# Two attention layers with routed experts on one core: maxima and queries ahead of the softmax sums in the order of ScalarE and VectorE

## The chip, the cores and the metric

One core of a Trainium2 chip runs the whole program in one launch. The metric is the device time of one execution in microseconds (us). Five engines work side by side, each in its own order: TensorE (PE in the profile; PEld are its weight loads), VectorE (DVE), ScalarE (ACT), GpSimd (POOL) and SyncE (SP), which starts most of the transfers. They wait for one another by semaphores.

## The reference

Two layers, each with a cross attention (2 x 1024 tokens of 256 values against 154 rows of context, 16 heads of 16) and a feed-forward part with experts:

```python
x = x + _L0_xattn_ref(_layernorm(x), ctx, ...)   # softmax(q k / sqrt(16)) v, then Wo
x = x + _L0_ffn_ref(_layernorm(x), ...)          # 9 experts, top 2 by a sigmoid gate, silu(x w1) * (x w3) w2
x = x + _L1_xattn_ref(_layernorm(x), ctx, ...)   # the same with a causal mask
x = x + _L1_ffn_ref(_layernorm(x), ...)          # 8 experts, given indices and weights, gelu
```

## The kernel before, in words

The 2048 tokens are 16 tiles of 128 rows, and two tiles make a unit, so each attention layer has 8 units. The attention is a software pipeline: a loop over slots k (line 831 on TensorE, 1093 on ScalarE, 1468 on VectorE, 546 on GpSimd) in which each engine works on several units at different stages, by an order written out by hand. In slot k the names mean:

- f = unit k+2: statistics, rstd1_of, shift1 and scale1 (line 984) normalise the input.
- n = unit k+1: norm_turned and xnT_out turn it, queries (line 680) projects tile 0 and tile 1, q_bias (line 1327, VectorE) adds the bias, q_high (line 999, ScalarE) and q_low (line 481, GpSimd) split it in a high and a low part, q_turned (through line 597) and qT_out (line 1008) turn it. In slot 7 and later there is no n.
- a = unit k: 16 score products (scores, line 703), eight for each tile and two heads in each. peak (line 1342) takes the maximum of each on VectorE; in the masked units 0 and 4 of layer 1 a masking addition (line 1339) comes ahead of each peak. high and low_of (lines 1351, 1355) split the maxima. Scores use two PSUM banks in turn, so scores i+2 waits for peak i.
- e = unit k-1: maxima_turned (through line 597) turns the maxima into PSUM bank bT, m_out (line 1015, ScalarE, two copies) puts them beside the queries, scores_turned (lines 735 to 742) computes ten pairs of transposed scores with the maxima taken off, and exponent (line 1024) takes the exponential of each.
- p = unit k-2: weigh (lines 759 and 765) multiplies with the values. Its half 0 fills the columns of the sums and its half 1 those of the values, and only half 1 signals, once for each half of the heads (pv_mm). sums_ln and sums_out (lines 1031 and 1036, ScalarE) turn a half's sums into reciprocals, as exp(-ln), and normalise (line 1362, VectorE) multiplies the half by them. output (line 776) projects, residual (line 1368) adds.
- r = unit k-3, only in layer 0: norm2_turned (through line 597), x2T_out (line 1060), gates (line 795), and on VectorE gate, best, where, number, choose, count and so on give each token's experts and its place. GpSimd scatters the rows to the experts (line 492), after q_low in its order. add_bo (line 466) and, in layer 1, the gather of the expert results for the next units (line 475) stand behind the scatter. combine (line 1302, VectorE, near the start of the slot) reads the gathered rows.

TensorE's order in a slot: scores 0, 1, norm_turned, scores 2, weigh half 0, scores 3, maxima_turned, scores 4, queries tile 0, weigh half 1, scores 5, norm2_turned, queries tile 1, scores 6, scores_turned 0, scores 7, gates, q_turned, then scores and scores_turned in turn with output and q_turned between.

Two small rules tie these together. All transposes share bank bT: each waits until the copy that reads the previous one is done (turn_free), so norm2_turned waits for m_out. The products in bank bD share in the same way (out_free): queries of tile 1 waits for q_bias of tile 0, gates waits for q_bias of tile 1. Slots in which p and e are both there are 2 to 8.

Of the kernel before, what the change touches and what calls it, by code (L numbers as in the profile page):

```python
# [99 lines left out]
def program(nc, x, ctxt, pack0, pack1, w13, w2, gate, gbias, u1, u2, eidx, ewts, fbias, out):  # L100
    with ExitStack() as ctx:
# [173 lines left out]
        def unit_at(k, lag):  # L275

            return k - lag if 0 <= k - lag < NU else None
# [11 lines left out]
        def routed(L, u):  # L289
            return L == 0 or u is not None and u < UB  # L290
# [675 lines left out]
        def _(ac):  # L966
            a = nc.scalar

            def attention(L):
# [68 lines left out]
                def rstd2_of(u):  # L1038
                    U = NU * L + u
                    ac.wait_ge(s["var2"], 2 * U + 2)  # L1040
                    a.activation(rstd2[:], mv2[:, :, 1], ACT.Ln, bias=eps[:, 0:1]).then_inc(s["ln2"], 1)
                    ac.wait_ge(s["ln2"], U + 1)
                    a.activation(rstd2[:], rstd2[:], ACT.Exp, scale=-0.5).then_inc(s["rstd2s"], 1)

                def scale2(u):
                    U = NU * L + u
                    ac.wait_ge(s["nmr2s"], U + 1)
                    if U >= 2:

                        ac.wait_ge(s[f"scattered{U % 2}"], 64 * (U // 2))  # L1050
                        ac.wait_ge(s["x2T_mm"], min(U - 1, NU))
                    for x in range(UT):
                        a.activation(xn2[:, U % 2, x], X[:, UT * u + x], ACT.Identity, bias=nmr2[:, x:x + 1],
                                     scale=rstd2[:, x:x + 1]).then_inc(s["xn2s"], 1)
# [38 lines left out]
                for k in range(FIRST + 1, LAST):  # L1093
                    f, n, e, p = (unit_at(k, lag) for lag in (-2, -1, 1, 2))
                    r = unit_at(k, 3) if L == 0 else None
                    if k < 0:
                        n = None

                    def on(u, step, *more):
                        if u is not None:  # L1100
                            step(u, *more)

                    on(n, xnT_out)
                    on(f, rstd1_of)
                    on(f, scale1)
                    on(p, sums_ln, 0)
                    on(p, sums_out, 0)
                    on(e, m_out)
                    on(n, q_high, 0)
                    on(p, sums_ln, 1)  # L1110
                    on(p, sums_out, 1)
                    on(r, x2T_out)
                    on(n, q_high, 1)
                    on(e, exponent, 0)
                    on(n, qT_out, 0, 0)
                    on(e, exponent, 1)
                    on(e, exponent, 2)
                    on(n, qT_out, 0, 1)
                    on(e, exponent, 3)
                    on(e, exponent, 4)  # L1120
                    on(n, qT_out, 1, 0)
                    on(e, exponent, 5)
                    on(e, exponent, 6)
                    on(n, qT_out, 1, 1)
                    on(e, exponent, 7)
                    on(e, exponent, 8)
                    if p is not None and routed(L, p):
                        rstd2_of(p)
                    on(e, exponent, 9)
                    if p is not None and routed(L, p):  # L1130
                        scale2(p)
# [40 lines left out]

            ac.wait_ge(s["consts"], CONSTS)
            attention(0)
            ffn(0)
            attention(1)
            ffn(1)


        @block.vector  # L1180
        def _(dv):
# [79 lines left out]
            def attention(L):  # L1261
# [206 lines left out]
                for k in range(FIRST + 1, LAST):  # L1468
                    f, n, a, p = (unit_at(k, lag) for lag in (-2, -1, 0, 2))
                    r = unit_at(k, 3) if L == 0 else None  # L1470
                    if k < 0:
                        n = None
                    norm2 = p if p is not None and routed(L, p) else None

                    def on(u, step, *more):
                        if u is not None:
                            step(u, *more)

                    on(a, peak, 0)
                    if L == 1:  # L1480
                        on(f, combine)
                    on(f, stats1, 0)
                    on(a, peak, 1)
                    on(f, stats1, 1)
                    on(a, peak, 2)
                    on(f, aggr1)
                    on(f, shift1)
                    on(a, peak, 3)
                    on(p, normalise, 0)
                    on(a, peak, 4)  # L1490
                    on(n, q_bias, 0)
                    on(a, peak, 5)
                    on(p, normalise, 1)
                    on(n, q_bias, 1)
                    on(a, peak, 6)
                    on(a, peak, 7)
                    on(a, high, 0)
                    on(r, gate)
                    on(a, low_of, 0)
                    on(a, peak, 8)  # L1500
                    on(r, best)
                    on(a, peak, 9)
                    on(r, where)
                    on(p, residual, 0)
                    on(a, peak, 10)
                    on(r, number)
                    on(norm2, stats2_of, 0)
                    on(a, peak, 11)
                    on(r, choose)
                    on(p, residual, 1)  # L1510
                    on(a, peak, 12)
                    on(r, count)
                    on(norm2, stats2_of, 1)
                    on(a, peak, 13)
                    on(r, add_up, 0)
                    on(norm2, aggr2)
                    on(r, add_up, 1)
                    on(a, peak, 14)
                    on(a, peak, 15)
                    on(a, high, 1)  # L1520
                    on(r, place)
                    on(norm2, shift2)
                    on(a, low_of, 1)
                    on(r, ranks)
                    on(r, rows_at)
# [35 lines left out]
            dv.wait_ge(s["consts"], CONSTS)  # L1561
            route1()
            attention(0)

            dv.wait_ge(s["cnt_mm"], 1)
# [10 lines left out]
            go(v.tensor_tensor(w[:], w[:], wsum[:].unsqueeze(2).broadcast_to((P, NT, 2)), ALU.mult))  # L1576
            ffn(0)
            attention(1)
            ffn(1)
            dv.wait_ge(s["fb_added"], UB)  # L1580
# [64 lines left out]
```

## Time and profile before

| | us |
|---|---|
| median of 3 runs | 1051.92 (1045.35 to 1053.11) |
| the profiled execution, its own time | 1043.82 |
| span of the profiled execution, first to last instruction | 1042.2 |
| TensorE busy | 871.3 (84%) |
| ScalarE busy | 367.5 (35%) |
| VectorE busy | 354.8 (34%) |
| GpSimd busy | 196.8 (19%) |

The attention of layer 0 lies between about 48 and 240 us, its experts to about 600 us, the attention of layer 1 to about 842 us, its experts to the end. Busy shares are averages over these four stages. In a timeline a row gives start, length, engine, line, operation, what is written and read, how many instructions, and in brackets how long the engine was idle before it and what ended that.

### The profile page before, as it was taken

To read this page: it belongs to the slowest core of one execution; us is meant where nothing else is said; L and a number is where in the kernel's file an instruction comes from. 1 tells how busy PE (TensorE), PEld (TensorE's weight loads), DVE (VectorE), ACT (ScalarE), POOL (GpSimd) and SP (SyncE) were. 2 spreads that over 40 slices of the span, in tenths; PEclk is the share of its full clock that TensorE was granted. 3 is DMA by queue.
4 is the path that set the end of the run, shared out by engine and by line. 5 is a ranking of instruction groups with operands and counts; after the bars stand their busy time and mean duration, and the time that the engine had idled before them with its cause. 6 is when DMAs were issued, how large, how long until landed. Compare 5 with 4: busy or idle time off the path is not lost. (4 is left out here: it accounts for less than half of the span.)

```text
span 1042.2 us, 18723 instructions
## 1 busy us (share of the span) xinstructions
PE 871.3 (84%) x6606; PEld 726.0 (70%) x6607; DVE 354.8 (34%) x1022; ACT 367.5 (35%) x748; POOL 196.8 (19%) x270
## 2 busy tenths in 40 slices
PE   6688889872999999999999645887887779999970
PEld 3355666652899999999999333665575469999970
DVE  5365666424312112121122427665655100000002
ACT  2466776541121111111212141775564511222210
POOL 3121132222000000000000623233332000000015
PEclk9599999885899999999999855899998989999995
DMA  9300000014565665665655212201100165655513
GB/s 303 154 1 1 2 31 32 27 36 156 205 245 207 223 233 203 233 221 206 238 210 192 81 56 82 96 25 38 41 32 11 62 252 196 203 197 169 183 61 121
DMA packets 33757, 137.24 MB, mean 132 GB/s; under 512 B 5952, under 2 KB 17344, under 8 KB 24096
## 3 DMA queue, kind: packets, MB, share of 16 engines
q1 hardware_dynamic: 26064, 115.57, 31.2%
q0 software_dynamic: 7632, 20.85, 5.9%
q8 instruction: 39, 0.64, 0.3%
q14 instruction: 22, 0.18, 0.1%
HBM read 117.52 MB, written 18.87 MB: 131 GB/s over the span
## 5 line engine op out<-in xcount | busy, mean ns | idle before, releaser
L916 PE MATMUL bank<-xtT,arena 128*128 128x128 f32 x2496 | 292.2, 277 | 0.0
L916 PEld LDWEIGHTS bank<-xtT,arena 128*128 128x128 f32 x2496 | 287.2, 194 | 0.1
L925 PE MATMUL bank<-arena,hidT 128*128 (+1 forms) x848 | 193.8, 380 | 1.4 <-DVE xy L1544 1.4
L925 PEld LDWEIGHTS bank<-arena,hidT 128*128 128x128 f32 x848 | 156.3, 190 | 21.0 <-issue 2.2
L569 POOL DMA_DIRECT2D ffn<-xy x63 | 34.2, 542 | 515.0 <-DVE xy L1544 515.0
L703 PE MATMUL bank<-fast 96*128 96x308 f32 x256 | 95.3, 386 | 36.0 <-DVE nmax L1342 35.0
L1342 DVE TENSOR_REDUCE nmax<-bank 128x2 f32<-128x308 f32 x224 | 102.0, 470 | 36.8 <-PE bank L703 35.3
L1544 DVE COPY xy<-bank 128x256 f32<-128x256 f32 x63 | 26.8, 425 | 233.5 <-PE bank L925 233.5
L597 PE MATMUL bank<-ident,arena 128*96 128x128 f32 (+2 forms) x384 | 73.0, 304 | 29.7 <-ACT fast L1015 11.0
L1024 ACT ACTIVATE arena<-bank 128x512 f32<-128x512 f32 x160 | 90.5, 598 | 20.3 <-PE bank L735 15.3
L703 PEld LDWEIGHTS bank<-fast 96*128 96x128 f32 x256 | 51.9, 207 | 60.0 <-DVE nmax L1342 36.9
L1143 ACT COPY xtT<-bank 128x256 f32<-128x256 f32 x63 | 23.5, 372 | 173.2 <-PE bank L597 173.2
L597 PEld LDWEIGHTS bank<-ident,arena 128*96 128x96 f32 (+2 forms) x384 | 47.7, 141 | 51.1 <-issue 28.5
L1533 DVE TENSOR_TENSOR hidT<-arena,bank 128x512 f32<-128x512 f32 x40 | 27.5, 687 | 139.3 <-PE bank L916 139.2
L735 PE MATMUL bank<-fast 128*128 128x256 f32 x256 | 63.3, 329 | 5.3 <-ACT arena L1024 4.2
L481 POOL TENSOR_TENSOR arena<-hidT,arena 128x256 fp32r<-128x256 f32 x32 | 23.3, 728 | 201.7 <-ACT arena L999 201.6
L1008 ACT CAST fast<-bank 96x512 fp32r<-96x512 f32 x64 | 37.4, 584 | 42.0 <-PE bank L597 41.9
L735 PEld LDWEIGHTS bank<-fast 128*128 128x128 f32 x256 | 45.1, 207 | 10.1 <-ACT arena L1024 6.4
L680 PE MATMUL bank<-pack,hidT 128*128 128x256 f32 x128 | 43.6, 473 | 9.8 <-DVE hidT L1327 8.3
L1160 ACT ACTIVATE hidT<-bank 128x512 f32<-128x512 f32 x46 | 27.5, 597 | 63.3 <-PE bank L916 63.3
L1152 ACT ACTIVATE arena<-bank 128x128 f32<-128x128 f32 x40 | 11.1, 278 | 101.1 <-PE bank L916 101.1
L1150 ACT ACTIVATE arena<-bank 128x512 f32<-128x512 f32 x40 | 23.9, 597 | 59.6 <-PE bank L916 59.6
(179 smaller groups left out, 961.6 us busy)
## 6 DMA issues: line engine op xcount, KB each, us to landing
arena<-in_w SPq DMA_DIRECT2D x40, 1408.0 KB, 6.1
arena<-in_u SPq DMA_DIRECT2D x31, 1024.0 KB, 4.8
xy<-rows SPq DMA_DIRECT2D x63, 128.0 KB, 5.0
ffn<-xy POOLq DMA_DIRECT2D x63, 128.0 KB, 3.6
arena<-in_w SPq DMA_DIRECT2D x9, 768.0 KB, 9.3
rows<-xtT SPq DMA_DIRECT2D x17, 128.0 KB, 4.4
pack<-in_pack SPq DMA_DIRECT2D x2, 1024.0 KB, 7.0
X<-in_x SPq DMA_DIRECT2D x1, 1792.0 KB, 8.0
```

Of the source, the lines that this page charges most:

```text
L569: gp.dma_start(ys[L][bass.ds(i * P, P), :], yt[:, u, :]).then_inc(s[f"yt_out{u}"], 16)
L597: return t.transpose(dst, src, ident[0:n, 0:n])
L680: m = t.matmul(bD[:, 0:D], xnT[:, k, x * P:(x + 1) * P], wq[:, k, :], start=k == 0, stop=k == KC - 1)
L703: t.matmul(bS[n % 2][:, 0:HP * C], qT[0:PK, U % 3, j, x * P:(x + 1) * P], kblk[0:PK, u // UB, j].rearrange("p h c -> p (h c)"), start=True ...
L735: i = t.matmul(dst, kblk[:, b, m, k, 0:P], qT[:, U % 3, m, :], start=True, stop=not more)
L916: m = t.matmul(dst, w[:, k, n * P:(n + 1) * P], xtT[:, u, k, :], start=k == 0, stop=k == KC - 1)
L925: m = t.matmul(mY[:, 0:D], hidT[:, u, c * P:(c + 1) * P], arena[:, bass.ds(e * SW[L] + c * D, D)], start=c == 0, stop=c == nk - 1)
L1008: a.copy(qT[0:PK, U % 3, 4 * half:4 * half + 4, x * P:(x + 1) * P], bT[0:PK].rearrange("p (j n) -> p j n", j=4)).then_inc(s["qT_cp"], 1)
L1024: a.activation(probs[:, m], bE[(ME * U + m) % 2][:], ACT.Exp).then_inc(s["exped"], 1)
L1160: a.activation(hidT[:, u, j * 4 * P:(j + 1) * 4 * P], mG[3 * u + j][:], ACT.Gelu).then_inc(s["acted"], 1)
L1342: inc(v.tensor_reduce(nmax[:, x, HP * j:HP * (j + 1)], src, AX.X, ALU.max, negate=True), "maxed")
L1533: inc(v.tensor_tensor(hidT[:, u, 0:4 * P], acts[:, 0:4 * P], mG[3 * u + 1][:], ALU.mult), "hided")
```

## The change

Two orders within a slot. On ScalarE m_out and the first q_high stand ahead of both sums_ln and sums_out. On VectorE both q_bias stand ahead of the first normalise, together with peaks 4 and 5; peak 6 stands between the two normalises.

```diff
@@ ScalarE, slot of attention @@
                     on(f, scale1)
+                    on(e, m_out)
+                    on(n, q_high, 0)
                     on(p, sums_ln, 0)
                     on(p, sums_out, 0)
-                    on(e, m_out)
-                    on(n, q_high, 0)
                     on(p, sums_ln, 1)
                     on(p, sums_out, 1)
                     on(r, x2T_out)
@@ VectorE, slot of attention @@
                     on(a, peak, 3)
+                    on(n, q_bias, 0)
+                    on(a, peak, 4)
+                    on(a, peak, 5)
+                    on(n, q_bias, 1)
                     on(p, normalise, 0)
-                    on(a, peak, 4)
-                    on(n, q_bias, 0)
-                    on(a, peak, 5)
+                    on(a, peak, 6)
                     on(p, normalise, 1)
-                    on(n, q_bias, 1)
-                    on(a, peak, 6)
                     on(a, peak, 7)
                     on(a, high, 0)
```

## Rows read from the trace of the kernel before

**Rows 1.** The page, 40 equal slices of 26 us: TensorE's granted clock, in tenths.

```profile
PEclk9599999885899999999999855899998989999995
```

**Rows 2.** Busy time by slot: stretch, length, PE, PEld, DVE, ACT, POOL, clock, DMA.

```profile
140.47:162.59 22.12, 19.58 (x191) 14.55 (x190) 14.12 (x53) 15.93 (x33) 6.61 (x7) 1.00 0.08 26
765.66:789.11 23.45, 18.00 (x171) 12.50 (x170) 13.18 (x26) 12.79 (x24) 10.30 (x10) 0.95 0.07 23
```

**Rows 3.** Waits, 100 to 240 us: who waited for whom, us, times, longest.

```profile
PE bank L597 <- ACT fast L1015: 11.0, 6, 2.1
```

**Rows 4.** Timeline of slot 5 of layer 0, from 143 us.

```profile
143.17 0.38 PE L597 MATMUL bank<-ident,arena 128*128 128x128 f32 x2
...
145.09 1.93 PE L765 MATMUL bank<-arena 128*32 128x256 f32 x32
146.22 0.39 ACT L1031 ACTIVATE arena<-bank 128x256 f32<-128x256 f32 x1 [2.69 <-PE bank L765]
...
147.08 1.92 ACT L1015 CAST fast<-bank 32x1024 fp32r<-32x1024 f32 x2
...
149.14 0.63 PE L597 MATMUL bank<-ident,arena 128*128 128x128 f32 x4 [1.78 <-ACT fast L1015]
...
149.60 1.03 PE L680 MATMUL bank<-pack,hidT 128*128 128x256 f32 x4
...
150.40 0.57 ACT L1060 COPY hidT<-bank 128x512 f32<-128x512 f32 x1
...
150.87 0.41 DVE L1327 SCALAR_TENSOR_TENSOR hidT<-bank,pack 128x256 f32<-128x256 f32 x1
151.20 0.85 DVE L1342 TENSOR_REDUCE nmax<-bank 128x2 f32<-128x308 f32 x2
151.32 0.62 ACT L999 CAST arena<-hidT 128x512 fp32r<-128x512 f32 x1 [0.35 <-DVE hidT L1327]
...
151.43 1.03 PE L795 MATMUL bank<-gw,hidT 128*128 128x9 f32 x8 [0.28 <-DVE hidT L1327]
151.84 0.59 ACT L1024 ACTIVATE arena<-bank 128x512 f32<-128x512 f32 x1
152.01 0.73 POOL L481 TENSOR_TENSOR arena<-hidT,arena 128x256 fp32r<-128x256 f32 x1 [1.57 <-ACT arena L999]
152.09 0.68 DVE L1351 CAST arena<-nmax 128x16 fp32r<-128x16 f32 x1
...
153.54 1.03 PE L776 MATMUL bank<-pack,arena 128*128 128x256 f32 x4
...
160.90 0.17 DVE L1351 CAST arena<-nmax 128x16 fp32r<-128x16 f32 x1
```

**Rows 5.** Timeline of slot 6 of layer 1, from 773 us.

```profile
773.47 1.13 PE L680 MATMUL bank<-pack,hidT 128*128 128x256 f32 x4 [0.93 <-DVE hidT L1327]
...
776.06 0.41 DVE L1327 SCALAR_TENSOR_TENSOR hidT<-bank,pack 128x256 f32<-128x256 f32 x1
...
777.03 0.59 ACT L1024 ACTIVATE arena<-bank 128x512 f32<-128x512 f32 x1
```

**Rows 6.** Waits, 620 to 860 us.

```profile
DVE X L1302 <- DMA xy<-ffn,yp: 14.8, 3, 8.3
...
PE bank L680 <- DVE hidT L1327: 5.8, 7, 1.4
```

**Rows 7.** Timeline of slot 9 of layer 0, the last with sums, from 228 us.

```profile
228.67 0.38 ACT L1031 ACTIVATE arena<-bank 128x256 f32<-128x256 f32 x1 [3.27 <-PE bank L765]
...
229.53 0.39 ACT L1031 ACTIVATE arena<-bank 128x256 f32<-128x256 f32 x1
...
230.40 0.43 DVE L1362 TENSOR_TENSOR arena<-bank,arena 128x256 f32<-128x256 f32 x1 [0.44 <-ACT arena L1036]
```

**Rows 8.** Busy time of slot 4 of layer 1, the masked one, columns as in rows 2.

```profile
712.01:740.77 28.76, 21.44 (x175) 14.45 (x175) 19.61 (x55) 15.53 (x32) 11.01 (x12) 0.91 0.13 39
```

**Rows 9.** Timeline of slot 7 of layer 0: the gate products.

```profile
193.37 1.87 PE L795 MATMUL bank<-gw,hidT 128*128 128x9 f32 x8
```

## The prediction
> **What bounds the kernel now.** I read the page first: its slices give where TensorE's clock is whole, and the attention stages are the stretches 75 to 240 us and 668 to 842 us [rows 1]. The edit touches nothing outside them. Next the engine sums for single slots: a full slot of layer 0 lasts 22.12 us with TensorE busy for 19.58 and ScalarE for 15.93; a slot of layer 1 lasts 23.45 us with 18.00 and 12.79 [rows 2]. So TensorE is the bound of a slot, at about nine tenths, and what can be won is the stalls between its instructions. The waits of layer 0 then name one stall: the transposes of line 597 wait for ScalarE's line 1015 (m_out) six times, 11.0 us in all [rows 3]. The timeline of one slot shows how it comes about [rows 4]. TensorE turns the maxima at 143.17 to 143.55, and m_out could start then; but it stands behind sums_ln and sums_out of half 0. These wait for the value half of weigh (line 765, 145.09 to 147.02), so sums_ln starts at 146.22, and m_out runs 147.08 to 149.00. norm2_turned, which needs the bank that m_out empties, starts at 149.14 after 1.78 us of idle TensorE. Behind it the second projection of queries, q_bias at 150.87, q_high at 151.32, gates at 151.43 and exponent 0 at 151.84 all follow.
>
> In layer 1 there is no norm2_turned, and the same cause bites elsewhere: q_bias of tile 0 stands on VectorE behind normalise 0 and peak 4, so the second projection waits for it, 0.93 us in the slot shown [rows 5] and 5.8 us over seven waits [rows 6]. q_bias of tile 1 then stands behind normalise 1, hence behind m_out, q_high 0 and the second sums, and comes at 776.06 although its product was done at 774.60.
>
> **The change part by part.** No instruction is added or removed; the steps of two engines run in another order, and only those that hold both a unit p (sums, normalise) and a unit e (maxima) can change: slots 2 to 8 of each layer, 14 in all.
>
> *ScalarE, full slot of layer 0.* m_out may start once the maxima are turned and scale1 is done, near 143.6, and ends 1.92 us later, 145.5, under weigh, where ScalarE idled 2.69 us before 146.22 [rows 4]. q_high of tile 0 needs q_bias 0, which now comes directly after peak 3, when the first projection ends near 144.6; it runs at 145.5 to 146.1, still before the first sums are due. The two sums pairs then stand side by side. The last slot of layer 0 shows that case: sums_ln at 228.67 and 229.53, normalise 1 at 230.40 [rows 7]. So both pairs take 1.73 us, and the second ends near 146.22 + 1.73 = 147.95.
>
> *TensorE, same slot.* norm2_turned loses its 1.78 us and starts at 147.36; the projection ends at 148.85 (it started at 149.60 and lasts 1.03, so 150.63, less 1.78). *VectorE:* q_bias 1 starts at 148.90 in place of 150.87, as normalise 1 and the second sums no longer stand before it. x2T_out is free to run at 147.95 (150.40 before). So q_high 1, gates, q_turned and exponent 0 come 150.87 - 148.90 = 1.97 us earlier. What then is late next: normalise 0, peak 6, normalise 1 and peak 7 go in that order after q_bias 1, 0.42 + 0.42 + 0.42 + 0.42 us, and end near 151.0 against 152.05 before. scores 8, which needs peak 6, stands behind gates (149.46 to 150.5) and four transposes, and finds it done near 150.2. output, the reader of the normalised values, ran at 153.54 and now wants them near 151.6; they are there at 150.6. I take 2.0 us per slot for the four full slots 3 to 6.
>
> *Slots 7 and 8 of layer 0* have no queries. There m_out's 1.92 us simply goes from between the two sums pairs, and the six waits of [rows 3] count both slots. I take 1.8 us each. *Slot 2* has queries and no norm2_turned, as in layer 1: 2.2 us. Layer 0: 2.2 + 4 x 2.0 + 2 x 1.8 = 13.8 us.
>
> *Layer 1.* In the slot of [rows 5] the projection starts 0.93 us earlier, at 772.54, and lasts the 1.03 us of its twin; q_bias 1 comes at 773.6 in place of 776.06, 2.4 us earlier, and exponent 0 (777.03) with it unless TensorE is late. TensorE must do the projection, two scores, one turned pair, the transposes of q and another pair first, about 2.7 us, and reaches the pair that needs exponent 0 near 775.3; exponent 0 ends near 775.2. So 2.2 us for slots 2, 3, 5 and 6. Slot 4 is masked: each peak is two instructions and VectorE is busy for 19.61 us [rows 8]; only peak 4, one wait and the order of two peaks are won, and I take 1.6 us. Slots 7 and 8: 1.8 each. Layer 1: 8.8 + 1.6 + 3.6 = 14.0 us.
>
> Bounds of this. From above: all of TensorE's idle time in a slot, 22.12 - 19.58 = 2.5 in layer 0 and 5.4 in layer 1 [rows 2], so at most 7 x 2.5 + 7 x 5.4 = 55 us. From below: if the tail of the slot were tied to something that doesn't shift, nothing would be left, and if peaks 6 and 7 came later than the scores want them, a loss of up to the four VectorE instructions of 0.42 us, 1.7 us per slot, 24 us in all. The value taken, 27.8 us, is nearest to the rows of the stalls themselves (11.0 plus 5.8 us, and on ScalarE 1.97 and 2.4 per slot).
>
> *GpSimd.* q_low 1 follows q_high 1, and behind it in its queue stand scatter, add_bo and, in layer 1, the gathers for the next slot. All of these move forward with it. The gathers matter: VectorE waited 14.8 us in three waits for them [rows 6]. Their chain hangs on q_low, which shifts by as much as the slot shortens, so I leave those waits as they are. If the gathers did not shift, two slots would give their 2.2 back, 4.4 us. A second effect: the 0.68 us cast at 152.09 lasts as long as q_low 1 (152.01) and the same cast is 0.17 us elsewhere; now q_low 1 runs near 150.0, beside normalise and the peaks, and the cast is free.
>
> The Trainium skill (SBUF — State Buffer, section on the shared port pair) says that a VectorE operation with two SBUF inputs, or a copy in a fast mode, and a GpSimd operation shut each other out for a whole instruction. The trace agrees for the cast (0.68 against 0.17 us). By that rule the operations that now come beside q_low, normalise and the peaks, have a PSUM input and are not held, and the sum would be as it stands; if it held normalise too, each of the ten slots with queries would win 0.7 us less, and the sum would be 20.8 us.
>
> **The sum.** Profiled execution: 1043.82 us (span 1042.2). Less 27.8: 1016.0. That execution lies 8.1 us under the median of the runs, 1051.92, from which the same sum gives 1024.1; those runs spread over 1045.35 to 1053.11. I name the middle, 1020.
>
> **Rivals.**
> *(a) A part only.* The slot's start moves, and the second half takes some back: VectorE between peak 6 and the cast, the masked slot, the gathers. For it: the gain on VectorE at peak 7 is only 1.1 us in layer 0. Against it: in these slots VectorE has hardly more than half the slot to fill (14.12 of 22.12 us, 13.18 of 23.45) [rows 2]. 14 slots x 1.0 = 14 us, so about 1034.
> *(b) The clock gives more.* Gates take 1.03 us at full clock and 1.87 at 193.37 [rows 4, 9], on the lower of the two levels (1.2 in place of 2.4 GHz), right after the 1.78 us stall of that slot; the output projection beside it loses as much. The page shows the clock dip in slices of both attention stages [rows 1]. A dip costs some 1.7 us. If eight of them went with their stalls: 14 us more, about 1006. The Trainium skill (TensorE: Matmul & The Clock Gate, Part 1) says that low is the default and activity releases it, which would speak for this; no row shows that the short stalls alone cause the dips, as slots with equal stalls before 184 us have none.
> *(c) Nothing,* within 1%: the end of a slot is set by the chain of exponents and output, which would absorb the start. Against it: after exponent 0 TensorE has hardly a gap, so it carries the shift on. About 1048.
> *(d) Slower, by the clock.* Removing stalls changes where the low-activity stretches fall, and new stretches at 1.2 GHz appear in slots that had none. Each costs 1.7 us, so it decides beyond 27.8 / 1.7 = 16 new stretches, more than one per slot; with 22 of them, 1058. Denser matmuls speak against it: the full slots, the densest, show no dip.
>
> **How the numbers follow.** Forecast 0.64, (a) 0.16, (b) 0.10, (c) 0.06, (d) 0.04. Range 1003 to 1040: its low end takes in (b), its high end (a) together with the slower of the runs before. A measurement of this kernel can tell about 1% from no change, 10.5 us. Faster by over 1%: the forecast, (b) and most of (a), 0.88; within 1%: 0.08; slower: 0.04.
>
> **What would show it.** In the profile after, line 597 no longer waits for line 1015; m_out starts about 0.1 us after scale1, during weigh; the two sums_ln stand 0.86 us apart in every slot; q_bias 1 precedes normalise 0; the distance between the starts of weigh falls from 22.1 to about 20.1 us. It would be wrong if line 703 or 735 began to wait for line 1342 or 1024 by as much as was won, if the three waits for the gathers grew, or if the slots shortened and the number of half-clock stretches rose.

## The result and the profile after

| | before | after |
|---|---|---|
| median | 1051.72 us (4 runs, 1045.35 to 1053.11) | 1010.18 us (4 runs, 1009.16 to 1014.85) |
| profiled execution, own time | 1043.82 us | 1010.76 us |
| span | 1042.2 us | 1009.1 us |

The ratio is 0.9625 with a 95% interval of 0.9576 to 0.9675: the change makes the kernel 3.8% faster. Profile against profile 33.1 us went, by the medians 41.5. The forecast of 1020 was 10 us too high and on the right side; the sum had 27.8 us.

The starts of weigh (line 759) cut both traces into slots, which tells where the 33.1 us were (what was won is worked out before rounding):

| stretch | before | after | won |
|---|---|---|---|
| up to slot 2 of layer 0 | 75.5 | 77.4 | -1.9 |
| layer 0, slots 2 / 3 / 4 / 5 / 6 | 20.8 / 21.8 / 22.4 / 22.1 / 21.7 | 18.4 / 20.3 / 20.2 / 20.0 / 19.5 | 2.4 / 1.5 / 2.2 / 2.2 / 2.2 |
| layer 0, slots 7 / 8 | 20.5 / 19.7 | 15.6 / 14.9 | 5.0 / 4.7 |
| to slot 2 of layer 1 (experts) | 443.7 | 443.8 | -0.1 |
| layer 1, slots 2 / 3 | 21.0 / 22.8 | 18.8 / 19.0 | 2.2 / 3.9 |
| layer 1, slots 4 / 5 | 28.8 / 24.9 | 28.4 / 25.2 | 0.4 / -0.4 |
| layer 1, slots 6 / 7 / 8 | 23.5 / 20.1 / 16.5 | 20.9 / 15.8 / 13.5 | 2.6 / 4.2 / 3.0 |
| the rest | 216.5 | 217.4 | -0.9 |

Three patterns stand in it: about 2.2 us in most full slots (1.5 in slot 3 of layer 0, 3.9 in slot 3 of layer 1), 3.0 to 5.0 us in slots without queries, and almost nothing in slots 4 and 5 of layer 1.

The timeline of slot 5 of layer 0 after the change; the same rows of before are in [rows 4]. The slot starts at 136.29 us, the one of before at 140.47.

```profile
139.41 1.91 ACT L1015 CAST fast<-bank 32x1024 fp32r<-32x1024 f32 x2
...
141.35 0.62 ACT L999 CAST arena<-hidT 128x512 fp32r<-128x512 f32 x1
142.04 0.38 ACT L1031 ACTIVATE arena<-bank 128x256 f32<-128x256 f32 x1
...
142.91 0.38 ACT L1031 ACTIVATE arena<-bank 128x256 f32<-128x256 f32 x1
143.02 0.60 PE L597 MATMUL bank<-ident,arena 128*128 128x128 f32 x4
...
143.46 1.03 PE L680 MATMUL bank<-pack,hidT 128*128 128x256 f32 x4
143.66 0.59 ACT L1060 COPY hidT<-bank 128x512 f32<-128x512 f32 x1
...
144.52 0.42 DVE L1327 SCALAR_TENSOR_TENSOR hidT<-bank,pack 128x256 f32<-128x256 f32 x1 [0.83 <-PE bank L680]
...
144.87 0.41 DVE L1362 TENSOR_TENSOR arena<-bank,arena 128x256 f32<-128x256 f32 x1
144.98 0.62 ACT L999 CAST arena<-hidT 128x512 fp32r<-128x512 f32 x1 [0.74 <-DVE hidT L1327]
145.09 1.03 PE L795 MATMUL bank<-gw,hidT 128*128 128x9 f32 x8
...
145.51 0.59 ACT L1024 ACTIVATE arena<-bank 128x512 f32<-128x512 f32 x1
145.58 0.41 DVE L1362 TENSOR_TENSOR arena<-bank,arena 128x256 f32<-128x256 f32 x1
145.68 0.73 POOL L481 TENSOR_TENSOR arena<-hidT,arena 128x256 fp32r<-128x256 f32 x1 [2.90 <-ACT arena L999]
...
146.41 0.18 DVE L1351 CAST arena<-nmax 128x16 fp32r<-128x16 f32 x1
```

The reader is to see m_out and the first q_high under weigh, ahead of the first sums, which still start 5.75 us into the slot (146.22 - 140.47 before, 142.04 - 136.29 after). norm2_turned (line 597) has no wait in brackets any more, and q_bias 1 comes 8.23 us into the slot where it came at 10.40. The two sums_ln stand 0.87 us apart. The cast of line 1351 takes 0.18 us, 0.68 before, because q_low (line 481) is over when it starts.

Busy time by slot, columns as in [rows 2]: first slot 5 of layer 0, then its slot 7, then slots 3 and 4 of layer 1.

```profile
136.29:156.25 19.96, 19.41 (x191) 14.58 (x191) 13.71 (x53) 15.96 (x33) 6.60 (x7) 1.00 0.08 28
...
175.76:191.32 15.56, 14.59 (x160) 10.76 (x159) 10.30 (x44) 9.92 (x21) 3.83 (x4) 1.00 0.11 36
```

```profile
668.87:687.83 18.96, 17.77 (x176) 12.83 (x175) 13.50 (x41) 15.52 (x33) 8.62 (x9) 1.00 0.11 37
687.83:716.23 28.40, 21.32 (x176) 14.28 (x175) 19.61 (x55) 15.26 (x31) 12.39 (x13) 0.88 0.15 46
```

TensorE now works for 19.41 of the 19.96 us of a full slot: in the full slots of layer 0 next to nothing is left to win by order alone. Slot 4 of layer 1 still runs with a clock of 0.88 and 7 us of idle TensorE. The waits of layer 1 and its lead-in (600 to 830 us) name two candidates:

```profile
DVE X L1302 <- DMA xy<-ffn,yp: 16.5, 3, 8.2
...
PE bank L680 <- DVE hidT L1327: 0.5, 2, 0.3
```

Against [rows 6] the wait for q_bias fell from 5.8 to 0.5 us, and the wait for gathered rows rose from 14.8 to 16.5. Its longest, 8.2 us, lies in the lead-in, before slot 2 of layer 1; slots 4 and 5 have 4.62 and 3.69 us of it.

### The profile page after: what moved, and what is told of

It reads as the page before. It is cut to its first block and busy times, and to the rows that moved or that the text cites. A ratio compares the mean times of both kernels' runs of the same rounds, so it can differ in the third digit from the quotient of the medians.

```text
span 1009.1 us, 18723 instructions
## 1 busy us (share of the span) xinstructions
PE 861.8 (85%) x6606; PEld 720.9 (71%) x6607; DVE 351.6 (35%) x1022; ACT 366.7 (36%) x748; POOL 196.8 (20%) x270
## 5 line engine op out<-in xcount | busy, mean ns | idle before, releaser
L735 PE MATMUL bank<-fast 128*128 128x256 f32 x256 | 60.0, 314 | 3.0 <-ACT arena L1024 3.0
L735 PEld LDWEIGHTS bank<-fast 128*128 128x128 f32 x256 | 42.4, 194 | 6.8 <-ACT arena L1024 4.9
```

The costliest lines, as they stand in the source:

```text
L735: i = t.matmul(dst, kblk[:, b, m, k, 0:P], qT[:, U % 3, m, :], start=True, stop=not more)
```

## The experiments

Nine kernels ran, each beside runs of the kernel before on the same chip. Times are medians.

### Only m_out ahead

```diff
--- the kernel before, ScalarE
+                    on(e, m_out)
                     on(p, sums_ln, 0)
                     on(p, sums_out, 0)
-                    on(e, m_out)
                     on(n, q_high, 0)
```

> Of the whole change only m_out goes ahead of the first sums on ScalarE; q_high stays between the two sums pairs and VectorE keeps its old order. My theory (the sums stood ahead of three things, each of which is a link of the chain to exponent 0): line 597's wait for line 1015 goes, 1.78 us in slots 3 to 8 of layer 0, but q_bias 1 is still behind normalise 1. In the full slots the gain is under 1 us each, because q_high 0 now waits for a q_bias 0 behind normalise 0; in slots 7 and 8, which have no queries, the whole gain of the change appears, 4 to 5 us each in layer 0. In all 18 to 24 us under before. Rival (the bank's wait is the whole story in layer 0): nearly all of layer 0's 20 us, and 30 us in all.

Measured: 1026.55 us, ratio 0.9759 (0.9714 to 0.9804), 25.9 us under before. The full slots 3 to 6 of layer 0 won 0.88, 0.88, 0.87 and 0.88 us; slots 7 and 8 took 15.73 and 14.95 us, in layer 0 all but 0.2 us of what the whole change gives them. The timeline of slot 5 of layer 0:

```profile
145.22 0.60 PE L597 MATMUL bank<-ident,arena 128*128 128x128 f32 x4
...
146.31 1.13 PE L680 MATMUL bank<-pack,hidT 128*128 128x256 f32 x4 [0.48 <-DVE hidT L1327]
...
148.57 1.03 PE L795 MATMUL bank<-gw,hidT 128*128 128x9 f32 x8 [0.62 <-DVE hidT L1327]
```

The 1.78 us in front of line 597 are gone. In their place stand two waits for q_bias of 1.1 us together, one in front of the second projection and one in front of gates, where the kernel before had 0.28 us [rows 4]; so 0.8 us came back. The rival falls for full slots. The total by the medians lies 2 us above my range, but not because of any slot: slots 7 and 8 won what was expected, and the two profiled executions differ by 18.4 us (1043.82 and 1025.46), which is inside it. The rest is the distance between the profiled execution of before and its median.

### Only VectorE's order

```diff
--- the changed kernel, ScalarE (VectorE as changed)
-                    on(e, m_out)
-                    on(n, q_high, 0)
                     on(p, sums_ln, 0)
                     on(p, sums_out, 0)
+                    on(e, m_out)
+                    on(n, q_high, 0)
```

> Only VectorE's order is changed; ScalarE keeps sums, m_out, q_high, sums. My theory: 597 still waits 1.78 us six times, slots 7 and 8 stay as before (20.5 and 19.7 us in layer 0), q_bias 1 moves by 0.2 us in layer 0 and by 2.4 us in layer 1, where q_high 1 is then held by ScalarE's queue and moves by 0.8 us. Gain 3 to 6 us. Rival (VectorE's order is what matters in layer 1, as its 0.93 us stalls go): 8 us or more in layer 1 alone.

Measured: 1041.12 us, ratio 0.9914 (0.9874 to 0.9955). Slots 4 and 5 of layer 0 won 0.18 and 0.17 us; slots 2, 3 and 6 lost 0.5, 0.4 and 1.1. In slots 2 and 6 the granted clock was 0.92 and 0.93, where it was 1.00 before. Slots 7 and 8 took 19.10 and 19.30 us, 1.4 and 0.4 less than expected: in slot 7 of this execution the gates ran at 1.06 us and only the first output product after them at 1.91, so the same stall doesn't bring the clock down at the same point each time. Layer 1 won 4.4 us by slots (157.46 to 153.06). The gain of 11.3 us by the medians is above the 3 to 6 expected, while the two profiled executions differ by 3.2 us (1043.82 and 1040.59), which is what the slots and the stretches around them add up to. So the rival's 8 us in layer 1 do not show in the profile. What makes the rest is open; the profiled execution of before was one of its fastest. The halves' sum, 25.9 + 11.3 us, is near the 41.5 of the whole, but slot by slot it isn't additive: 0.88 + 0.17 us alone, 2.16 together. A full slot has a chain of three links in series, m_out, q_bias 0 and q_bias 1, and each half of the change uncovers the other's link.

### The second q_bias back behind the normalises

```diff
--- the changed kernel, VectorE
-                    on(n, q_bias, 1)
                     on(p, normalise, 0)
                     on(a, peak, 6)
                     on(p, normalise, 1)
+                    on(n, q_bias, 1)
```

> The changed kernel, but on VectorE q_bias 1 goes back behind normalise 1 and peak 6 (the first q_bias stays ahead). As both sums pairs now end at 1.73 us after their start, q_bias 1 comes at about 148.9 + 1.5 in the frame of the slot of layer 0, so q_high 1, gates and exponent 0 lose 1.3 to 1.6 us in each of ten slots: 13 to 16 us slower than the changed kernel. Rival (the second q_bias's place has slack, gates and exponents wait for something else): under 4 us slower.

Measured: 1019.87 us, ratio to before 0.9684 (0.9648 to 0.9721), 9.7 us over the changed kernel. In slot 4 of layer 0 the loss is 0.85 us (21.06 against 20.21), not 1.3 to 1.6. I had set all three instructions in front of q_bias; but VectorE waits 0.83 us for the second projection in the changed kernel, and normalise 0 fits in that wait. Only peak 6 and normalise 1 delay it. The rival's 4 us are passed, so the place of the second q_bias matters. Slot 5 took 22.43 us, 2.5 more than in the changed kernel; its first output product ran at the lower clock there (1.91 us), behind a wait of 0.95 us in front of gates. Slots 2 and 3 of layer 1 had a granted clock of 0.92 too and took 2.7 and 2.6 us more, while slot 5 of layer 1 took 2.8 less. So the 0.85 us of a quiet slot are the chain's, and much of the 9.7 us is the clock's.

### Slots without queries: the stall and the clock

Slots 7 and 8 won 3.0 to 5.0 us where I had set 1.8. Three kernels test that.

```diff
--- the changed kernel, ScalarE: in slots 7 and 8 the old order
+                    if k >= NU - 1:
+                        on(p, sums_ln, 0)
+                        on(p, sums_out, 0)
+                        on(e, m_out)
+                        on(n, q_high, 0)
+                    else:
+                        ...
```

> The changed kernel, but in slots 7 and 8 of both layers (no queries there) ScalarE takes m_out behind the first sums again. Theory A (the 1.9 us stall also brings TensorE's clock down there, and the clock doubles the price): layer 0's slots 7 and 8 go back from 15.6 and 15.0 to about 20.5 and 19.7 us, with gates at 1.87 us, and the whole is 14 to 17 us slower than the changed kernel. Theory B (the clock dips in before came from elsewhere, by chance of phase): only the stall comes back, 1.9 us per slot, 7 to 8 us in all, gates stay at 1.03 us.

Measured: 1026.89 us, ratio to before 0.9758 (0.9716 to 0.9799), 16.7 us over the changed kernel. Slots 7 and 8 of layer 0 took 20.52 and 19.68 us (20.54 and 19.68 in the kernel before). Its timeline of slot 7:

```profile
183.16 0.63 PE L597 MATMUL bank<-ident,arena 128*128 128x128 f32 x4 [1.78 <-ACT fast L1015]
184.47 1.88 PE L795 MATMUL bank<-gw,hidT 128*128 128x9 f32 x8
187.71 1.91 PE L776 MATMUL bank<-pack,arena 128*128 128x256 f32 x4
```

The same two groups in slot 7 of the changed kernel:

```profile
182.90 1.06 PE L795 MATMUL bank<-gw,hidT 128*128 128x9 f32 x8
184.66 1.03 PE L776 MATMUL bank<-pack,arena 128*128 128x256 f32 x4
```

The mirror of it is the kernel before with the new order in slots 7 and 8 only, on both engines.

```diff
--- the kernel before
+                    if k >= NU - 1:
+                        ...
+                    else:
+                        ...
```

> The kernel before, with the new order on both engines in slots 7 and 8 only. Theory A (stall and clock together): these four slots win 15 to 17 us, the others nothing, so 15 to 17 us under before. Theory B (stall alone, clock by chance): 7 to 8 us.

Measured: 1036.74 us, ratio 0.9867 (0.9819 to 0.9915). Slots 7 and 8 took 15.57 and 14.95 us in layer 0, 16.14 and 13.52 in layer 1, so these four won 16.6 us. The whole won 15.7 us by the medians. The profiled execution won 11.5: in layer 1 slots 2, 4 and 5 were longer by 1.4, 2.2 and 2.0 us than in the profile of before and slot 3 shorter by 1.7, with the same instructions. It comes back below.

Both point to the clock, but both also remove the stall. The third keeps the stall of m_out and fills it.

```diff
--- the kernel before, TensorE
+                def filler():
+
+                    for _ in range(3):
+                        t.matmul(bD[:, 256:512], ones[:], X[:, NT - 1, :], start=True, stop=True)
+
...
+                    if L == 0 and k >= NU - 1 and e is not None:
+                        filler()
                     on(r, norm2_turned)
```

> The kernel before with its old orders; in slots 7 and 8 of layer 0 three extra products (ones by a tile of X, into a part of a bank that is not in use, results read by nobody) stand on TensorE ahead of norm2_turned, about 1.55 us of work that fits in the 1.78 us wait for m_out. The wait for m_out itself stays. Theory A (idle TensorE is what brings the clock down): gates run at 1.03 in place of 1.87 us and the two slots take 17.4 and 16.8 us, 3 us less each, 6 us in all, though the stall is still there. Theory B (the clock falls for another reason): slots and clock as before, 0 us or slightly slower.

Measured: 1046.13 us, ratio 0.9941 (0.9923 to 0.9959), 6.9 us under before by the medians. A kernel with extra work is faster, by little but beyond its interval. Slots 7 and 8 took 17.54 and 16.76 us (expected 17.4 and 16.8). The timeline of slot 7, in which line 1022 is m_out, line 793 the extra products and line 800 the gates:

```profile
190.14 1.92 ACT L1022 CAST fast<-bank 32x1024 fp32r<-32x1024 f32 x2
190.25 1.46 PE L793 MATMUL bank<-X,ones 128*128 128x256 f32 x6
...
192.20 0.63 PE L597 MATMUL bank<-ident,arena 128*128 128x128 f32 x4 [0.48 <-ACT fast L1022]
...
193.50 1.06 PE L800 MATMUL bank<-gw,hidT 128*128 128x9 f32 x8
...
195.26 1.03 PE L776 MATMUL bank<-pack,arena 128*128 128x256 f32 x4
```

norm2_turned still starts 2.06 us after m_out began, as in the kernel with the old order there (m_out at 181.10, line 597 at 183.16). So m_out's delay is whole, but gates and output run at full clock. The two slots won 5.9 us. The two profiled executions differ by 1.7 only (1043.82 and 1042.13), because slots 2 to 5 of layer 1 took 3.7 us more than in the profile of before, though nothing was changed there. Of the 4.98 us that slot 7 won, 20.54 - 17.54 = 3.0 us are the clock's and 2.0 us the stall's. This is shown for slots 7 and 8 of layer 0.

### Where slots 4 and 5 of layer 1 lost it

The gain of these slots should have been 1.6 and 2.2 us; it was 0.4 and -0.4. The timeline of the changed kernel around the start of slot 4 at 687.83:

```profile
685.48 0.98 POOL L475 DMA_INDIRECT xy<-ffn,yp  x1 [0.16 <-issue]
...
692.06 1.67 DVE L1302 SCALAR_TENSOR_TENSOR X<-xy,wts,X 128x256 f32<-128x256 f32 x4 [4.62 <-DMA xy<-ffn,yp]
...
695.01 0.63 PE L703 MATMUL bank<-fast 96*128 96x308 f32 x1 [4.66 <-DVE nmax L1342]
...
698.55 1.10 PE L759 MATMUL bank<-arena 64*32 64x256 f32 x16
```

The gathers start 16.6 us into slot 3 and started 18.8 us into it before (707.96 - 689.19), so they moved forward by the 2.2 us that q_high won. Slot 3, however, became 3.9 us shorter, since its half-clock stretch went as well; so VectorE reaches combine earlier still and waits 4.62 us where it had waited 2.94. TensorE stands for 4.66 us (2.97 before), and the values half of weigh then runs at the lower clock (1.10 for 0.66 us, as it did before). In slot 5 VectorE's wait hardly grew, from 3.50 to 3.69 us, but TensorE's longest went from 1.72 to 3.21 us, and the granted clock of the slot fell from 0.96 to 0.86.

How much of this does the change do? The profile of the kernel before with the new order in slots 7 and 8 only has slots 2 to 6 as the kernel before has them. Its slots 3 and 4 of layer 1:

```profile
680.81:701.94 21.13, 18.22 (x176) 12.87 (x175) 13.62 (x40) 15.75 (x33) 8.62 (x9) 1.00 0.10 33
701.94:732.85 30.91, 22.36 (x176) 14.50 (x175) 19.63 (x55) 15.36 (x32) 11.87 (x13) 0.88 0.12 39
```

Here slot 3 ran at full clock without the change. Its gathers start 18.8 us into it, as in the profile of before, and combine waits 4.58 us in slot 4 and 3.47 in slot 5. The filler kernel shows the same: slots 3 to 5 of 21.1, 30.6 and 27.0 us, gathers at 18.8, waits of 4.52 and 3.60. So with slot 3 at full clock on both sides, slot and gathers shift by the same 2.2 us (21.1 to 19.0, 18.8 to 16.6) and the waits stay as they are. Against these two profiles slots 4 and 5 won 2.2 to 2.5 and 1.6 to 1.8 us. What made them look lost is one stretch at the lower clock, which fell in slot 3 in the profiled execution of before (granted clock 0.93) and in slot 2 in the other two (0.92).

The waits are long in all of them. If the gathers are the cause, moving them alone must free the slots:

```diff
--- the changed kernel, GpSimd
+                    if L == 1 and unit_at(k, -3) is not None:
+                        gather(k + 3)
                     if r is not None and routed(L, r):
                         scatter(r)
                     ...
-                    if L == 1 and unit_at(k, -3) is not None:
-                        gather(k + 3)
```

> The changed kernel, and in layer 1 GpSimd issues the gathers for the next unit ahead of the scatter and add_bo rather than behind them. Theory: in slots 4 and 5 of layer 1 VectorE waits 4.62 and 3.69 us for gathered rows, since four scatters and add_bo (6.4 us) stand ahead; these waits go, and with them the half-clock stretch that follows each (the weigh products at 1.10 for 0.66 us), so slots 4 and 5 lose 3 to 7 us each, 8 to 12 us in all. Rival (the waits have slack, VectorE-bound slot 4 hides them, or residual now waits for a later add_bo): under 3 us.

Measured: 996.27 us, ratio to before 0.9472 (0.9436 to 0.9509), 13.9 us under the changed kernel. The amount is a little above the 8 to 12, and its place is other than expected: slots 4 and 5 took 26.31 and 20.73 us and won 2.1 and 4.5 (and slot 7 lost 1.4), while the stretch between slot 8 of layer 0 and slot 2 of layer 1 fell from 443.80 to 434.52 us. There, in the lead-in of layer 1, one wait for rows was 8.2 us; it is 2.1 now. I had not looked for it, as the change doesn't touch that wait.

```diff
--- the kernel before, GpSimd
+                    if L == 1 and unit_at(k, -3) is not None:
+                        gather(k + 3)
                     if r is not None and routed(L, r):
                         scatter(r)
                     ...
-                    if L == 1 and unit_at(k, -3) is not None:
-                        gather(k + 3)
```

> The kernel before with only GpSimd's order changed in layer 1: gathers ahead of scatter and add_bo. Theory (this edit and the change are independent in the lead-in of layer 1, where a wait of 8.3 us for gathered rows falls to about 2.1, and partly in slots 4 and 5, whose waits were 2.94 and 3.50 us): 9 us from the lead-in, 5 to 6 from slots 4 and 5, so 12 to 16 us under before, as 14 us were won on the changed kernel. Rival (the edit pays only once the slots are short): 9 us or less, all of it in the lead-in.

Measured: 1033.76 us, ratio 0.9872 (0.9812 to 0.9932). 7.0 us are in the lead-in (436.71 against 443.74), 1.7 in slot 3 and 1.1 in slot 5; slot 4 did not move (28.89). Of 15.9 us by the medians, the profiled executions show 10.0. The amount fits the theory. Against the profile of before the shares in slots 4 and 5 would fit the rival, which said that there the move pays once the slots are short. But slot 3 ran at full clock here (21.1 us); against the two profiles named above that have it so, slot 4 won 1.7 to 2.0 us and slot 5 3.1 to 3.3. So the move pays there in the old order too.

```diff
--- the changed kernel: from slot 0 on, the gathers ahead of q_low too
+                    if L == 1 and k >= 0 and unit_at(k, -3) is not None:
+                        gather(k + 3)
                     if n is not None:
                         for x in range(UT):
                             q_low(n, x)
                     ...
+                    if L == 1 and k < 0 and unit_at(k, -3) is not None:
+                        gather(k + 3)
                     if r is not None and routed(L, r):
                         scatter(r)
```

> The changed kernel with the gathers of layer 1 at the very start of GpSimd's slot, ahead of q_low too (in the slot before the first one, behind q_low as in the run before). Theory: with gathers ahead of the scatter no wait for rows was left in slots 4 and 5, so nothing more is to be had there; the first q_low may now stand behind the gathers, but those start early in the slot and take 5 us while q_high 0 comes 6 us into it. Within 4 us of the run with gathers ahead of the scatter. Rival (rows that come earlier lift more, or gathers hold q_low): more than 5 us to either side.

Measured: 990.40 us, ratio to before 0.9427 (0.9390 to 0.9463), the fastest of the study, 5.9 us under the one before it by the medians. The two ran on different chips, though, each beside its own runs of the kernel before (1052.98 and 1049.69 us): by the ratios the difference is 4.7 us, with intervals that overlap, and by the profiled executions 3.6 (995.51 and 991.95). So it isn't decided whether the total lies outside the 4 us expected. What is clear is that something was left in slot 4, against the theory: it took 21.90 us in place of 26.31, slot 5 won 1.0, and the lead-in lost 1.8 (436.32 against 434.52).

```profile
687.50:709.40 21.90, 19.85 (x189) 13.79 (x178) 17.77 (x52) 16.30 (x33) 6.69 (x7) 1.00 0.09 30
```

With gathers only ahead of the scatter, combine had no wait for rows in slot 4, yet its four instructions took 3.32 us there, 1.66 in this run, and the clock was down at its first projection (1.91 us). GpSimd's scatter and add_bo ran beside combine in that order and no longer do so in the last one. In the trace three of the four instructions took 0.48 us, also beside a scatter, and the fourth took 2.14, from 679.21 to 681.35 us, across the whole of add_bo (679.75 to 681.05). TensorE then stood for 1.59 us ahead of the stretch at the lower clock. How much of the 4.4 us is the one and how much the other was not taken apart.

## Why the prediction was right, and where it was off

**The chain of a full slot: right, to a few tenths.** Sums 5.75 us into the slot, both pairs side by side, norm2_turned without its stall, q_bias 1 ahead: forecast at 8.43 us into the slot, measured 8.23. The slot went from 22.12 to 19.96 us, 2.16 won where the text set 2.0; the four full slots together won 8.0 us, as forecast (1.54 in slot 3, where TensorE now waits 0.55 us for the addition behind the gates, line 1388). That m_out alone would not do, and that the second q_bias has its own price, is shown by two of the runs.

**Slots without queries: the term was mis-sized.** "I take 1.8 us each" measured 5.0, 4.7, 4.2 and 3.0, together 17.0 us for the four in place of 7.2. The stall's part was as set (about 2.0 us in slot 7 of layer 0); what was missing is the clock. The text had it as rival (b), at a tenth, and priced a dip at 1.7 us. Slots 7 and 8 of layer 0 show 3.0 and 2.9 us per slot (20.54 - 17.54, 19.68 - 16.76), as scores, transposes and turned pairs slow down with gates and output. I had also argued that equal stalls in the full slots come without a dip. That holds for that profile, and it says little: equal stalls gave a dip in slots 7 and 8 and none in slots 3 to 6, which hold the four full-width products of the two projections besides. It isn't a rule either: in the run with only VectorE's order slot 6 of layer 0 did dip behind the same 1.78 us (norm2_turned 0.88 for 0.63 us, the second projection 1.92 for 1.03). That the projections make the difference was not tested by itself.

**Slots 4 and 5 of layer 1: set at 1.6 and 2.2, measured 0.4 and -0.4.** Between the two profiled executions the step "their chain hangs on q_low, which shifts by as much as the slot shortens, so I leave those waits as they are" did not come true: the chain shifted by 2.2 us and slot 3 by 3.9, and the waits went from 2.94 and 3.50 to 4.62 and 3.69 us. But the 1.7 us between the two shifts are the clock's in that one execution of before. Against the two other profiles with the old order in slots 2 to 6 the step held, and the slots won 2.2 to 2.5 and 1.6 to 1.8. What the text lacked is that the rows it took as the state before hold a low-clock stretch that moves from one execution to the next.

**The sum.** Layer 0: 13.8 forecast, 20.1 measured; layer 1: 14.0 and 15.8. Together 35.9 by slots; the stretches around them took 2.9 back. That the total came within 10 us owes something to luck: the slots without queries gave 9.8 us more than set, slots 4 and 5 of layer 1 3.8 less, and the stretches around the slots took 2.9 us.

**"Only those that hold both a unit p and a unit e can change": wrong.** On VectorE the first q_bias now stands ahead of peak 4 in slots 0 and 1 too, where there is no p. Of the 1.9 us lost in front of slot 2 of layer 0, 0.7 are there when the scores begin at 48 us; the rest lies in slot 1, where some score products run at the lower clock in the trace of after (0.46 for 0.30 us). This is not chance. All six profiles with the first q_bias in its new place in these slots have two to six score products of 0.44 us and more between 59 and 72 us besides the one of 0.49 us that all eleven profiles have, and slot 2 starts at 76.7 to 77.6 us; the five with VectorE's old order there have none besides, and slot 2 starts at 75.5 to 76.1 us. How the order brings it about was not taken apart.

**The frame.** The profiled execution of before was 8 us under its median, the one after lies at its median (1010.76 and 1010.18). So the medians show 8 us more than the profiles do. The text saw the 8 us and took the middle. The runs of before that stand beside the first experiments tell what they go with: the one at 1043.75 us has a mean granted clock of 0.904, as the profiled one has, and the five from 1052.4 to 1055.3 us have 0.893 to 0.895. So a typical run of before holds more of the lower clock than the profile that the forecast was read from.

**GpSimd and the shared port.** Normalise and the peaks that came beside q_low kept their 0.41 and 0.47 us, and the cast fell from 0.68 to 0.18. By the Trainium skill (SBUF — State Buffer, section "Who interferes with whom") a VectorE instruction with at most one input in SBUF, outside the two-port modes, isn't held by GpSimd, and the trace agrees: both read PSUM.

**Rival (d), slower by new stretches at the lower clock,** did not come as a whole, though single slots show them: slot 1 of layer 0 and slot 5 of layer 1 (0.96 to 0.86) in the changed kernel, and 2.5 us in slot 5 of layer 0 in the run with q_bias late.

## What to carry to other kernels

In an in-order queue, put what gates the bottleneck engine ahead of what merely is ready to be written first: here the sums could not start before weigh's end, and everything behind them waited for nothing of theirs. Changes to such a chain aren't additive; look for the next instruction of the chain in each queue. And a stall of TensorE in a light stretch can cost more than its length: here 2.0 us of it cost 5.0.

When a stage gets shorter, go through the transfers issued in it: those whose issue shifts less than the stage does become the next wait. And take the state before from more than one execution: a stretch at the lower clock behind the issue of the gathers hid 1.7 us of a wait in the one that was read here.

## What the runs showed of the hardware that was not expected

Three products in each of two slots, whose result nobody reads, made the kernel faster by 6.9 us by the medians (ratio 0.9941, 0.9923 to 0.9959) and by 5.9 us in these two slots: gates went from 1.87 to 1.06 us and the output products from 1.91 to 1.03, between 1.2 and 2.4 GHz, though the wait for m_out stayed. The Trainium skill (TensorE: Matmul & The Clock Gate, Part 1) says that activity releases the throttle and idleness brings it back; the run agrees, and shows that stalls far shorter than a slot count: filling 1.46 us of a 1.78 us wait kept the clock up. In slots 3 to 6, which have the projections too, the same wait left it whole in the four profiles with the old order there, but not always: with only VectorE's order changed slot 6 dipped behind it.
